# 16-head attention on one chip: key planes without padding, score matmuls on 32-row strips, two heads to a read

**Profile.** The page is one execution under the profiler, slowest core; times in us unless marked ns, Lnnn a source line. Parts: engine busy times, 40 slices in busy tenths (PEclk is TensorE's granted clock), DMA queues, the critical chain, the costliest instruction groups (busy, mean ns, idle before and its releaser), DMA issues. The chain is left out here.

```text
span 472.7 us, 7398 instructions; the slowest of 8 cores (459.6 to 472.7 us)
## 1 busy us (share of the span) xinstructions
PE 412.0 (87%) x2493; PEld 255.2 (54%) x2493; DVE 281.8 (60%) x736; ACT 244.7 (52%) x473; POOL 92.5 (20%) x136
## 2 busy tenths in 40 slices
PE   5889999999999888867899995986898998997892
PEld 2445555555545644444566563953564554544892
DVE  2389986868437601438777701636678779673533
ACT  1516466766776552344466784548284243323453
POOL 5361001111114221200000001304001366510000
PEclk9899999999999998698899997788589599999798
DMA  6111120100000000001205200962525000000000
GB/s 164 21 24 44 28 61 24 26 6 5 7 7 3 10 6 1 0 1 28 49 23 148 77 5 4 299 197 44 134 44 134 1 1 1 1 1 1 1 1 11
DMA packets 25721, 19.45 MB, mean 41 GB/s; under 512 B 11380, under 2 KB 22452, under 8 KB 25300
## 3 DMA queue, kind: packets, MB, share of 16 engines
q1 hardware_dynamic: 25252, 17.81, 15.0%
q0 software_dynamic: 432, 1.18, 0.9%
HBM read 11.75 MB, written 1.18 MB: 27 GB/s over the span
## 5 line engine op out<-in xcount | busy, mean ns | idle before, releaser
L546 ACT ACTIVATE attn_pr<-psum 128x512 f32<-128x512 f32 (+1 forms) x216 | 112.6, 586 | 51.7 <-PE psum L677 51.3
L605 DVE TENSOR_REDUCE attn_mx<-psum 128x1 f32<-128x512 f32 x128 | 82.6, 685 | 18.4 <-PE psum L665 17.9
L665 PE MATMUL psum<-kpad,qp 128*128 128x512 f32 (+3 forms) x256 | 87.7, 397 | 6.0 <-DMA kpad<-attn_kc 2.4
L677 PE MATMUL psum<-qp,kpad 128*128 128x256 f32 (+3 forms) x320 | 80.8, 340 | 1.8 <-ACT attn_pr L546 1.3
L601 DVE CUSTOM_DVE_ANT_0 psum<-psum,maskq_sb 128x128 f32<-128x128 f32 (+3 forms) x128 | 59.2, 520 | 29.6 <-PE psum L665 29.3
L665 PEld LDWEIGHTS psum<-kpad,qp 128*128 128x128 f32 x256 | 44.3, 191 | 46.5 <-issue 28.7
L677 PEld LDWEIGHTS psum<-qp,kpad 128*128 128x128 f32 x320 | 53.7, 194 | 24.3 <-ACT attn_pr L546 14.2
L690 PE MATMUL psum<-attn_pr,v 128*32 128x256 f32 (+3 forms) x640 | 62.3, 462 | 0.4 <-POOL attn_pr L503 0.2
L503 POOL TENSOR_SCALAR_AFFINE_SELECT attn_pr<-attn_pr 128x512 f32<-128x512 f32 x32 | 20.4, 636 | 85.9 <-ACT attn_pr L546 85.9
L1282 ACT ACTIVATE attn_p<-psum 128x512 f32<-128x512 f32 (+3 forms) x40 | 17.9, 468 | 32.7 <-PE psum L1392 32.6
L510 POOL TENSOR_TENSOR attn_ct<-attn_oe,attn_inv 128x512 f32<-128x512 f32 (+1 forms) x7 | 7.9, 1122 | 124.1 <-ACT attn_inv L563 124.1
(11 more groups left out here) (184 smaller groups left out, 624.5 us busy)
## 6 DMA issues: line engine op xcount, KB each, us to landing
ex_w<-in_w SPq DMA_DIRECT2D x44, 128.0 KB, 3.2
kpad<-attn_kc SPq DMA_DIRECT2D x52, 64.0 KB, 2.0
pick<-in_pick POOLq DMA_DIRECT2D x1, 1024.0 KB
attn_qa<-attn_qa SPq DMA_DIRECT2D x2, 512.0 KB, 4.1
attn_kb<-attn_ka SPq DMA_DIRECT2D x2, 512.0 KB, 4.5
attn_values<-attn_vs SPq DMA_DIRECT2D x2, 512.0 KB, 3.8
ex_w<-attn_values SPq DMA_DIRECT2D x2, 512.0 KB
ex_w<-in_x SPq DMA_DIRECT2D x2, 256.0 KB, 4.4
```

Source lines behind the costliest of these rows:

```text
L546: act.activation(pr[chunk_no[n, c] % RING][:, j:j + heads, a:a + w], tiles[at % TILES][:, 0:heads * w].rearrange("p (j q) -> p j q", q=w), ...
L605: last_read = dve.reduce_max(dst, w[:, 0:heads * keys].rearrange("p (j k) -> p j k", j=heads), AX.X, negate=True)
L665: last = pe.matmul(w[:, keys * h:keys * h + keys], qp[:, job.g, q:q + P], kpad[:, job.g, j + h, BANK * x:BANK * x + keys], start=True, sto ...
L677: last = pe.matmul(tiles[at % TILES][:, job.at(c, h)], kpad[:, job.g, j + h, P * c:P * c + P], qp[:, job.g, job.q0 + a:job.q0 + job.qw], s ...
```

**Old kernel.**

- time, median of 3 runs: 474.63 us (473.17 to 480.45)
- span of the profiled execution, slowest core: 472.7 us
- spans of the eight cores: 459.6 to 472.7 us
- TensorE matmul / weight load busy: 412.0 us (87%) / 255.2 us (54%)
- VectorE busy: 281.8 us (60%)
- ScalarE busy: 244.7 us (52%)
- GpSimd busy: 92.5 us (20%)
- granted TensorE clock, mean of that core: 0.912

**Task.**

```python
x = layernorm(x + attn0(x))   # causal, 16 heads of 8 dimensions
x = layernorm(x + ffn0(x))    # 16-head attention without a mask, head size 4,
                              # then 8 experts with gelu, the best 2 of a router
x = layernorm(x + attn1(x))   # 16 heads of 64, reshaped and causal
x = layernorm(x + ffn1(x))    # 14 experts, best 2, clipped

# attn0, and without the causal line also the attention inside ffn0
scores = jnp.einsum('bhqd,bhkd->bhqk', q, k)
scores = jnp.where(causal, scores, -jnp.inf)
attn = jax.nn.softmax(scores / np.sqrt(HD), axis=-1)
ctx = jnp.einsum('bhqk,bhkd->bhqd', attn, v)
```

**Patch.** The four padded planes become one plane `kp` with all four heads, written by one read over two PSUM banks; the clears and the copies by DMA go. A head is now addressed by its 32 partitions: each matmul for maxima or scores has 32 rows. Two heads go one after the other into two banks, and VectorE reduces both in one instruction; the four work banks become two pairs. On the diagonal, the mask is added by a further matmul (identity times mask, 128 columns, bf16). Scores go in units of two heads, one and one over three banks, in turns; the second attention takes two chunks of keys at once. Query copies go from ScalarE to VectorE. The order of work is laid out from assumed costs of VectorE's and ScalarE's reads, with four instead of three buffers of exponentials. The rest of the diff replaces names and indices.

```diff
@@ -158,12 +158,11 @@
...
-        self.kpad = sb("kpad", [P, G, HG, S], F32R)
+        self.kp = sb("kp", [P, G, S], F32R)
...
@@ -321,29 +320,23 @@
         self.g, self.q0, self.qw, self.causal = g, q0, qw, causal
         self.chunks = range((q0 + qw) // P if causal else CH)
         self.halves = range(2 if self.chunks[-1] >= CB else 1)
-
-        self.tiles = [(c, j, n) for c in self.chunks for n in (BANK // self.width(c),)
-                      for j in range(0, HG, n)]
-
-        self.maxima = [(c, x, j, n) for x in self.halves for c in range(qw // P)
-                       for n in (BANK // self.keys(c, x),) for j in range(0, HG, n)]
-
-    def first(self, c):
-
-        return max(0, P * c - self.q0) if self.causal else 0
-
-    def width(self, c):
-        return self.qw - self.first(c)
-
-    def at(self, c, i):
-
-        w = self.width(c)
-        return slice(i * w, i * w + w)
-
-    def ends_diagonal(self, i):
-
-        c, j, heads = self.tiles[i]
-        return self.causal and P * c >= self.q0 and j + heads == HG
+        self.each = 1 if causal else BANK // qw
+
+        self.panels = [self.chunks[c:c + self.each] for c in range(0, len(self.chunks), self.each)]
+
+        self.units = [(p, j, heads) for p in range(len(self.panels)) for j, heads in ((0, 2), (2, 1), (3, 1))]
+
+        self.maxima = [(c, x, j) for x in self.halves for c in range(qw // P) for j in range(0, HG, 2)]
+
+    def first(self, p):
+
+        return max(0, P * self.panels[p][0] - self.q0) if self.causal else 0
+
+    def width(self, p):
+        return self.each * self.qw - self.first(p)
+
+    def on_diagonal(self, p):
+        return self.causal and P * self.panels[p][0] >= self.q0
 
     def keys(self, c, x):
 
 def attention_steps(jobs, late):
...
+    timed, ready, made = [], [], {}
+    vector, after = 0.0, {}
     for n, job in enumerate(jobs):
...
+        if n >= 2:
+            vector = max(vector, ready[n - 2])
+        if job.g not in made:
+            made[job.g] = True
+            timed += [(vector - KEYS_AHEAD, ("keys", job.g, 0)), (vector - KEYS_AHEAD + 0.1, ("queries", job.g, 0))]
+        before = vector - 1.0
+        for i, (c, x, j) in enumerate(job.maxima):
+            timed.append((before, ("max", n, i)))
+            before, vector = vector, vector + 2 * job.keys(c, x) * VECTOR_NS + VECTOR_FIXED
+        timed.append((vector + 0.4, ("top", n, 0)))
+        ready.append(vector + 2.0)
+    scalar = 0.0
+    for n, job in enumerate(jobs):
+        scalar = max(scalar, ready[n])
+        before = scalar - 0.5
+        for i, (p, j, heads) in enumerate(job.units):
+            timed.append((before, ("score", n, i)))
+            before, scalar = scalar, scalar + heads * job.width(p) * SCALAR_NS + SCALAR_FIXED
+            if j + heads == HG:
+                timed.append((scalar + (1.6 if job.on_diagonal(p) else 0.7), ("weigh", n, p)))
+        timed.append((scalar + 2.6, ("out", n, 0)))
+        if n < len(jobs) - late:
+            timed += [(scalar + 8.0, ("reciprocal", n, 0)), (scalar + 14.0, ("inverse", n, 0))]
...
-MAX_FROM, MAX_TO, TOP_AT, KEYS_AT, RECIPROCAL_AT, INVERSE_AT = -0.3, 0.7, 0.8, 0.0, 0.1, 2.6
-LAG = 2
+VECTOR_NS, VECTOR_FIXED, SCALAR_NS, SCALAR_FIXED, KEYS_AHEAD = 1.04e-3, 0.15, 0.83e-3, 0.17, 4.0
 WORK_STEPS = ("max", "top", "keys", "queries", "inverse", "sums", "spread", "pack")
-WORK, TILES = 4, 3
-RING, OUTPUTS = 3, 4
-
-
-def attention_phase(nc, K, hb, tag, jobs, scale, late, ahead=(), clear=False):
+WORK = 2
+TURNS = (0, 1), (2,), (0,), (1, 2), (0,), (2,)
+RING, OUTPUTS = 4, 4
+
+
+def attention_phase(nc, K, hb, tag, jobs, scale, late, ahead=()):
...
-    kc = [ph.sb(f"kc{i}", [P, BANK], F32R) for i in range(2)]
-    pr = [ph.sb(f"pr{i}", [P, HG, widest]) for i in range(RING)]
+    pr = [ph.sb(f"pr{i}", [P, HG, BANK]) for i in range(RING)]
...
-    banks = Banks(ph, [K.bank(i) for i in range(WORK)])
-    tiles = [K.bank(WORK + i) for i in range(TILES)]
-    o_ps = K.bank(WORK + TILES)
+    banks = Banks(ph, [K.psum[:, 2 * i:2 * i + 2, :] for i in range(WORK)])
...
+    unit_banks, user = [], {}
+    for at in range(len(unit_no)):
+        taken = TURNS[at % len(TURNS)]
+        unit_banks.append((taken, max(user.get(b, -1) for b in taken)))
+        user.update(dict.fromkeys(taken, at))
...
+    def tile(at, w):
+
+        taken = unit_banks[at][0]
+        return K.psum[:, WORK * 2 + taken[0]:WORK * 2 + taken[-1] + 1, 0:w]
...
-            if clear:
-
-                for g, x in [k for k in keys_no if keys_no[k] >= DIRECT]:
-                    pool.memset(kpad[:, g, :, BANK * x:BANK * x + BANK].bitcast(F32), 0.0).then_inc(s_clear, 1)
...
-                if kind == "score" and jobs[n].ends_diagonal(i):
...
+                if kind == "weigh" and jobs[n].on_diagonal(i):
+
+                    a = jobs[n].first(i)
+                    x = pr[panel_no[n, i] % RING][:, :, a:a + P]
+                    pool.wait_ge(s_p, panel_units[n, i])
                     pool.affine_select(x, x, [[0, HG], [1, P]], ALU.is_ge, zero, base=0,
                                        channel_multiplier=-1).then_inc(s_sel, 1)
...
                 if kind == "keys":
...
+                    w = banks.filled(act, work[s])
+                    act.activation(kp[:, n, :].rearrange("p (x k) -> p x k", x=NB), w, ACT.Identity,
+                                   bias=hb.onerow[:]).then_inc(banks.free[work[s][0]], 1)
+                if kind == "top":
                     job, w = jobs[n], banks.filled(act, work[s])
-                    act.activation(qp[:, job.g, job.q0:job.q0 + job.qw], w[:, 0:job.qw], ACT.Copy)\
+                    act.activation(qp[:, job.g, job.q0:job.q0 + job.qw], w[:, 0, 0:job.qw], ACT.Copy)\
                        .then_inc(banks.free[work[s][0]], 1)
                 if kind == "score":
...
+                    p, j, heads = job.units[i]
+                    at, a, w = unit_no[n, i], job.first(p), job.width(p)
                     act.wait_ge(s_st, at + 1)
...
+                    if panel_no[n, p] >= RING:
+
+                        act.wait_ge(s_pv, panel_no[n, p] - RING + 1)
+                    act.activation(pr[panel_no[n, p] % RING][:, j:j + heads, a:a + w], tile(at, w), ACT.Exp,
+                                   scale=scale).then_inc(s_p, 1)
...
+                if kind == "queries":
+                    w = banks.filled(dve, work[s])
+                    nq = max(job.q0 + job.qw for job in jobs)
+                    if nq > BANK:
+                        src, dst = w, qp[:, n, :].rearrange("p (x k) -> p x k", x=NB)
+                    else:
+                        src, dst = w[:, 0, 0:nq], qp[:, n, 0:nq]
+                    dve.tensor_copy(dst, src).then_inc(banks.free[work[s][0]], 1)
...
+                    c, x, j = job.maxima[i]
                     w, keys = banks.filled(dve, work[s]), job.keys(c, x)
...
-                    dst = mx[:, n % 2, c, x, j:j + heads] if len(job.halves) == 2 else \
-                        mz[:, c, 32 * j + MROW:32 * (j + heads):32]
-                    if job.diagonal(c, x):
-
-                        for h in range(heads):
-                            last_read = dve.tensor_tensor_reduce(
-                                w[:, keys * h:keys * h + keys], w[:, keys * h:keys * h + keys], K.maskq[:, BANK - keys:], -1.0, BIG,
-                                ALU.add, ALU.min, dst[:, h:h + 1])
-                    else:
-                        last_read = dve.reduce_max(dst, w[:, 0:heads * keys].rearrange("p (j k) -> p j k", j=heads),
-                                                   AX.X, negate=True)
-                    last_read.then_inc(banks.free[work[s][0]], 1)
+                    dst = mx[:, n % 2, c, x, j:j + 2] if len(job.halves) == 2 else \
+                        mz[:, c, 32 * j + MROW:32 * j + 64:32]
+                    dve.reduce_max(dst, w[:, :, 0:keys], AX.X, negate=True).then_inc(banks.free[work[s][0]], 1)
...
                 if kind == "max":
...
+                    w, keys, q = banks.claim(pe, work[s]), job.keys(c, x), job.q0 + P * c
                     if n + i == 0:
...
-                        banks.read(pe, work["queries", n, 0])
...
-                    for h in range(heads):
-                        q = job.q0 + P * c
-                        last = pe.matmul(w[:, keys * h:keys * h + keys], qp[:, job.g, q:q + P],
-                                         kpad[:, job.g, j + h, BANK * x:BANK * x + keys], start=True, stop=True)
-                    last.then_inc(banks.full[work[s][0]], 1)
+                        banks.read(pe, work["queries", job.g, 0])
+                        banks.read(pe, work["keys", job.g, 0])
+                    diagonal = job.diagonal(c, x)
+                    for h in range(2):
+                        r = slice(32 * (j + h), 32 * (j + h) + 32)
+                        last_pass = pe.matmul(w[:, h, 0:keys], qp[r, job.g, q:q + P], kp[r, job.g, BANK * x:BANK * x + keys],
```

(139 more changed lines are left out.)

41 lines of the change are left out of this document (9 added, 32 removed).

**After the run.** The kernel now needs 24.4% more time.

The kernel after takes 590.07 us (median of 5 runs, 588.05 to 591.49), the kernel before beside it 473.74 us: a ratio of 1.2436, 95% interval 1.2366 to 1.2507. The change makes it a quarter slower, where 432 us was forecast.

The account below looks back on a forecast made before the run. TensorE was taken to set the pace, with the engines nearly level after the change. The first attention at 126 us (32 less) and the second at 57 (10 less) save 42 us, giving 432 us, range 406 to 460.

Parts of the forecast that it names:

- TensorE sets the pace in both attentions: Both 16-head attentions: TensorE is the busiest engine, 149.72 of 158 us in the first and 64.86 of 67 in the second.
- two heads on two strips overlap: Maxima and scores: if pairs overlap, the maxima give back about 44 us and the paired half of the scores 20.
- The rival that the prediction named: Strips don't overlap, 13 us of mask matmuls are added, about 486 us; slower by over 2% was given 0.06.
- the sum of TensorE's time: TensorE needs about 120 us in the first attention (149.7 less 43 plus 13) and 46 in the second.
- a lower clock: A TensorE that waits more might get a lower granted clock, eating part of the gain; no size given.
- 32 us off the first attention and 10 off the second: Attention times: 126 us for the first, 32 less, and 57 for the second, 10 less; 42 us in all.
- 43 us for maxima and scores: First attention: the amount taken off TensorE's 149.7 us for overlapping pairs.
- 13 for the masks: First attention: 128 added mask matmuls of 128 columns, estimated at 0.1 us each, 13 us.
- The 46 us of the second: Second attention: the time TensorE was expected to need after the change, against 64.86 us busy before.
- VectorE and ScalarE keep their work: VectorE stays near 100 us in the first attention and 44 in the second; exponentials stay near 112.6 us.
- a start and a tail: Order of work: the first job's maxima and the last job's tail stand alone, without overlap; no separate size given.

**Why the prediction was wrong.**

The main cause of the slowdown is the granted clock: operands of 32 rows let it fall from 0.97 to 0.57 in the first attention and from 0.96 to 0.58 in the second, 0.50 for most of both, and TensorE, which bounds both, then takes nearly twice as long for the same work: 1.94 us instead of 1.06 for eight matmuls of the weighing, which the change leaves as it was. With the strips alone put into the kernel before, it took 583.95 us instead of 473.82, at nearly the same low clock (0.59 in both); that is 110 us, where the whole change cost 116. With 128-row operands put back into the kernel after (padded planes, filled by DMA) the clock was 0.94 and 0.84, and it took 521.64 us.

- That TensorE sets the pace in both attentions was right, and it still does.
- That two heads on two strips overlap was right: 0.39 to 0.50 us for a pair of 512 columns at full clock, against 0.62 to 0.73 for two whole-array matmuls. The rival that the prediction named, strips that don't overlap and 486 us, therefore fell, although its time was on the right side.
- The step that failed is the sum of TensorE's time, "about 120 us there (149.7 less 43 plus 13) and 46 in the second". It priced the new matmuls from rows at a clock of 0.98 and took that clock along, where 0.57 was granted: TensorE was busy for 223 us in the first attention and 85 in the second. The prediction did say that a lower clock "would eat part of the gain", but for a TensorE that waits more. It hardly waited more: in the middle of the first attention it was busy 39.66 of 40 us at 0.50. The forecast took 32 us off the first attention and 10 off the second; from first step to last they became 79 and 26 us longer (242.0 against 163.4, 102.5 against 76.0).
- The gain was overrated even at full clock. With whole-array matmuls added that held the clock over nearly all of the first attention (0.93), the new kernel's own work there kept TensorE busy for 155 to 169 us, against 153.79 before. For the first attention the prediction took off 43 us for maxima and scores and added 13 for the masks, at an estimated 0.1 us each. Measured as groups, the 512-column maxima fell by 14.5 us, the scores as a whole not at all (59.1 against 58.0 us over all widths), and the masks took 17.1.
- The 43 us came from halving busy times of groups, and these overlap: in the first attention before they add up to 195 us, where TensorE was busy for 153.79. (The 46 us of the second don't come out of the same sum either: 64.86 less the other 21 is 44.) Half of the heads' scores go singly. With 128 rows in the same new order the scores took 67.2 us, so the strips did shorten them, by 8 us, after the rest of the change had lengthened them. The Trainium skill, page "TensorEngine Tiling (Array Packing)", Key Properties, says that a change of tiling mode drains the engine; no run here measures such a drain by itself.
- That VectorE and ScalarE keep their work was right: VectorE had 98.87 us in the first attention where 100 was forecast, and the exponentials took 115.6 us in all instead of 112.6.
- The order was taken as neutral, beyond a start and a tail. With 128 rows put back, the rest of the change was 49 us slower than the kernel before. Leaving out the mask matmuls as well made no difference to that (520.25 against 521.64 us), but the clock of the first attention was then 0.89 instead of 0.94, so this doesn't show that TensorE's queue was free. In the first attention the exponentials ran 37 us past the last maximum instead of 19. How the 49 us divide between the order, the units of two heads, one and one, the filling of planes, the two work buffers and a clock that is still a little lower (0.94 and 0.84 against 0.97 and 0.96) wasn't tried. The two costs don't add: 110 and 49 us apart, 116 together. That at half clock waits hide behind a TensorE that is busy anyway is a likely reason, but not shown.

That 32 rows in place of 128 bring the clock down is shown by the run that changed nothing else; why they do isn't. Nor is it shown how little whole-array work would hold the clock.

**What to carry to other kernels.**

Before a full-height matmul that multiplies mostly zeros is cut to the rows that count, look at the granted clock beside the busy time: here the padded matmuls came with a clock near 1.00, and the cut ones brought 0.50 at about the same busy share (92% of the first attention, 94% before), slowing all else on TensorE too. Price a change of TensorE's operands at both clocks, and try the operand change alone first. Don't take half of a group's busy time as the gain of overlapping pairs: the groups already overlap their neighbours, and here pairs for the maxima gave 13 us at high clock, and scores, half of them single strips, 8, each against 128 rows in the same order.

**What the hardware showed that was not expected.**

- TensorE busy for 39.66 of 40 us was at a granted clock of 0.50, with 68 of its 181 matmuls on 32-row strips; with these matmuls over 128 rows, three quarters of them zeros, the middle of the first attention ran at 1.00 (busy 18.75 of 20 us).
- Strips in only a part of the work are enough: in the second attention of the kernel before, with only the 64 matmuls for maxima as strips, of some 535, the clock was 0.59 and the attention took 120.6 us instead of 76.0.
- More work made the kernel faster: 256 whole-array matmuls with unused results, 590.07 to 563.48 us; half as many didn't hold the clock, and the time was 604.60 us.
